# A three-stage attention kernel: causal maxima 16 steps ahead of the scores instead of 8, first scores among the last down products, and the common wait before stage three split up

**Profile.** How to read it: one execution, slowest core, us unless ns; L and a number is a source line. 1 busy time by engine, 2 the same in 40 slices (tenths; PEclk the granted TensorE clock), 3 DMA queues, 4 the chain that set the end, 5 groups by cost and what they waited for, 6 DMA issues and landing times.

```text
span 989.6 us, 17011 instructions
## 1 busy us (share of the span) xinstructions
PE 856.6 (87%) x5944; PEld 572.4 (58%) x5944; DVE 664.9 (67%) x1574; ACT 429.3 (43%) x624; POOL 237.2 (24%) x279
## 2 busy tenths in 40 slices
PE   3789989898758989887898999979999989999997
PEld 2568787787736878764654554435444445444444
DVE  5653847657577574756267588857888877878961
ACT  3331322323033232222243466535666655666775
POOL 3751725525144242422121011100101000000010
PEclk9799999899869999999768799959999979989999
DMA  9000000000121121231212112211212112111000
GB/s 307 2 0 2 0 2 0 1 1 1 57 93 65 64 82 61 93 123 57 80 56 76 36 61 63 61 33 55 63 37 69 56 41 63 42 42 42 1 2 23
DMA packets 26241, 49.81 MB, mean 50 GB/s; under 512 B 3312, under 2 KB 12272, under 8 KB 25376
## 3 DMA queue, kind: packets, MB, share of 16 engines
q1 hardware_dynamic: 26160, 48.72, 15.6%
HBM read 33.77 MB, written 14.81 MB: 49 GB/s over the span
## 4 chain that ended last, share of the span: by engine, by line
PE 59%; DVE 20%; issue 9%; ACT 4%; DMA 2%; POOL 2%; SPq 0%; DVEq 0%; ACTq 0%; POOLq 0%
PE bank L768 15%; PE bank L728 14%; PE bank L436 11%; PE pairB L436 5%; PE pairA L436 5%; DVE mxp L1165 5%; PE pairB L748 3%; PE pairA L748 2%; DMA qs<-mT 1%; PE bank L777 1%; DVE tg L1028 1%; DVE hr L1033 1%; DVE stat L940 1%; DVE xn L949 1%; DVE hr L1151 1%
## 5 line engine op out<-in xcount | busy, mean ns | idle before, releaser
L1165 DVE TENSOR_REDUCE mxp<-bank 128x1 f32<-128x512 f32 x384 | 243.3, 683 | 36.2 <-PE bank L728 35.1
L728 PE MATMUL bank<-ks,qs 48*128 48x512 f32 (+3 forms) x640 | 236.0, 438 | 34.2 <-DVE mxp L1165 12.8
L915 ACT ACTIVATE pr<-pairA 128x1024 f32<-128x1024 f32 (+1 forms) x160 | 150.3, 939 | 156.8 <-PE pairA L748 155.9
L728 PEld LDWEIGHTS bank<-ks,qs 48*128 48x128 f32 x640 | 112.4, 200 | 146.5 <-issue 137.4
L768 PE MATMUL bank<-pr,vv 128*32 128x256 f32 (+1 forms) x2304 | 181.1, 402 | 0.0
L1304 POOL TENSOR_SCALAR_AFFINE_SELECT pr<-pr 128x256 f32<-128x256 f32 x128 | 51.6, 408 | 459.7 <-ACT pr L915 459.4
L915 ACT ACTIVATE pr<-pairB 128x1024 f32<-128x1024 f32 (+2 forms) x160 | 136.0, 850 | 24.2 <-PE pairB L748 18.6
L1170 DVE CUSTOM_DVE_ANT_0 junk<-bank,cmask 128x128 bf16<-128x128 f32 (+3 forms) x256 | 117.4, 485 | 31.3 <-PE bank L728 30.3
L748 PE MATMUL pairA<-qs,ks 49*128 49x512 f32 (+1 forms) x320 | 106.5, 461 | 7.4 <-DMA qs<-mT 7.2
L768 PEld LDWEIGHTS bank<-pr,vv 128*32 128x32 f32 x2304 | 69.3, 115 | 71.9 <-issue 35.3
L748 PE MATMUL pairB<-qs,ks 49*128 49x512 f32 (+2 forms) x320 | 86.4, 402 | 3.4 <-ACT pr L915 2.5
(11 more groups left out here) (150 smaller groups left out, 1155.0 us busy)
## 6 DMA issues: line engine op xcount, KB each, us to landing
ks<-scr_k SPq DMA_DIRECT2D x16, 392.0 KB
scr_q<-qks SPq DMA_DIRECT2D x24, 256.0 KB
scr_k<-qks SPq DMA_DIRECT2D x24, 256.0 KB
qs<-scr_q SPq DMA_DIRECT2D x64, 96.0 KB
ks<-scr_k SPq DMA_DIRECT2D x16, 294.0 KB
ks<-scr_k SPq DMA_DIRECT2D x16, 196.0 KB
out_y<-yo SPq DMA_DIRECT2D x16, 128.0 KB, 1.7
ks<-scr_k SPq DMA_DIRECT2D x16, 98.0 KB
```

The lines of the kernel that those rows point to most:

```text
L728: pe.matmul(bank_of(step)[:, 0:w], qs[slot][rows, tiles(i)], k_stack(j, p)[rows, c * BLK:c * BLK + w], start=True, stop=True).then_inc(S[" ...
L915: act.activation(pr[:, g % 4, :, off:], gu[g % 2][:, :, off:], ACT.Exp, scale=QK_SCALE)\
L1165: dve.tensor_reduce(to, scores[:], AX_X, ALU.max).then_inc(S["mx_red"], 1)
```

**Timings so far.**

| what | value |
|---|---|
| median of 3 runs | 1000.89 us (992.25 to 1002.17) |
| the profiled execution's own time | 991.33 us |
| its span | 989.6 us |
| PE busy | 856.6 us (87%) |
| DVE busy | 664.9 us (67%) |
| ACT busy | 429.3 us (43%) |
| chain that ended last | PE 59%, DVE 20%, issue 9%, ACT 4%, DMA 2% |
| maxima on DVE, L1165 | x384, 683 ns each, 243.3 us |
| masked maxima on DVE, L1170 | x256, 485 ns each, 117.4 us |
| idle before maxima products, PE L728 | 34.2 us, most of it DVE mxp L1165, 12.8 us |
| idle before scores, PE pairA L748 | 7.4 us, DMA qs<-mT 7.2 us |

**Reference program.**

```python
x = L0_attn_x                                   # [1, 2048, 256]
xn = layernorm(x)
x = x + linear_attention(xn) + ffn_and_routed(xn)        # layer 0
xn = layernorm(x)
# layer 1: 16 heads of 16, latent of 64, causal
q = (xn @ W_q.T).reshape(b, s, 16, 16).transpose(0, 2, 1, 3)
c_kv = xn @ W_dkv.T
k = (c_kv @ W_uk.T) ...; v = (c_kv @ W_uv.T) ...
scores = jnp.einsum('bhqd,bhkd->bhqk', q, k)
scores = jnp.where(causal, -jnp.inf, scores)
attn = softmax(scores / sqrt(16))
ctx = jnp.einsum('bhqk,bhkd->bhqd', attn, v)
x = x + ctx @ W_o_w.T + W_o_b + ternary_ffn(xn)          # gate, up, down of 704
```

**Modification.** The four values of `LEADS` go from 8 to 16. Two of the first four scores stand ahead of the last block's first down product and two ahead of its second; before, one stood ahead of the second and three after `into3`. The step `into3` is gone: TensorE and ScalarE and VectorE no longer wait there for all of stage two. ScalarE waits for it ahead of its first `cx`, VectorE ahead of its first `ct`, and TensorE only waits for the halves of the output weights, ahead of `fb`. SyncE's wait for all of stage two ahead of the load of step 3 stays. Since `whole_plan` takes every maximum ahead of the first one of step 3 out of the list of stage three, the longer lead also moves some steps in it.

```diff
-LEADS = (8, 8, 8, 8)
+LEADS = (16, 16, 16, 16)
...
-    "into2": [("ones_set", 1), ("vv_set", 2)], "into3": [],
+    "into2": [("ones_set", 1), ("vv_set", 2)],
...
     for s in plan2:
+        if s == ("d1", b, 0):
+            plan += first[:2]
         if s == ("d1", b, 1):
-            plan.append(first[0])
+            plan += first[2:]
         plan.append(s)
         if s in hooks:
             plan += take(2)
         if s == ("v", b, 1):
             plan += take(len(head))
-    return stage1_plan() + plan + [("into3",)] + loads[EARLY:] + first[1:] + plan3
+    return stage1_plan() + plan + loads[EARLY:] + plan3
...
@@ tensor
-                elif kind == "into3":
-                    stage2_over(pe)
-                    wait(pe, "w2p_lo", ("w2p", 7))
...
                 elif kind == "fb":
                     _, j, i = step
                     wait(pe, "fin_lo", ("fa", j, i))
+                    wait(pe, "w2p_lo", ("w2p", 7))
...
@@ scalar
-                elif kind == "into3":
-                    stage2_over(act)
...
                     s = j * PAIRS + p
+                    if s == 0:
+                        stage2_over(act)
                     if s >= 2:
...
@@ vector
-                elif kind == "into3":
-                    stage2_over(dve)
...
                     prev = before(step, ("ct",))
+                    if not prev:
+                        stage2_over(dve)
                     if prev:
```

**Outcome.** The kernel now needs 1.1% more time.

The changed kernel takes 1000.21 us (median of 20 runs, 994.51 to 1011.7), against 989.98 us (20 runs, 983.79 to 1004.81) for the kernel before. The ratio is 1.0108, with a 95% interval of 1.0082 to 1.0134: slower by about 1%. The profiled execution has a span of 996.8 us, 7.2 us more than before.

The account below looks back on a forecast made before the run. In stage three TensorE was taken to bound most of the span, with VectorE's maxima close behind. Gains of 7, 5, 3 and 1 us less losses of 5 and 2 gave about 9 us less: 991 us, between 975 and 1008.

Parts of the forecast that it names:

- That is 1 us for each of some five steps, +5 us: In group 0 the longer lead asks for stacks about 3 us after their load, while landing took 4.2 us: 5 us lost.
- the strongest way to the other side: Stack waits keep TensorE at half clock through group 0, 3 us more for each of seven steps: about 1014 us; slower 0.21.
- Late rows of maxima, minus 7 us: Where the query group changes, negated maxima leave about 5 us sooner, covering most of both waits: 7 of 9.2 us saved.
- Half clock after them, minus 5 us: Half clock after the two late rows costs about 8 and 6 us; a good third goes, 5 us saved.
- Maxima that wait for a bank, minus 3 us: Of the 11.4 us for which maxima wait on a bank, perhaps 3 us go.
- First scores among the down products, minus 1 us: First scores placed among the down products fill some idle time, 1 us saved.
- the split wait, nothing: Leaving out the common wait brings nothing, since step 3's leading maxima still wait for the last down product.
- A longer end, plus 2 us: The end, where ACT's exponentials leave TensorE idle 7 of 33 us, begins eight maxima earlier: 2 us lost.

**Why the prediction was wrong.**

The forecast was 991 us, 9 to 10 us faster than the 1000.89 us known then, with 975 to 1008 us as its range. The time of 1000.21 us lies in that range, but the kernel before measured 989.98 us beside it, so the change went the other way: 1.0108 (1.0082 to 1.0134). The forecast was made against a median of three runs that lay 11 us above the one of twenty, and no chain of terms could mend that; but the sum of the terms was wrong by itself, minus 9 us where some 10 us were added. That the time fell into the range is luck, since the base was 11 us too high.

**The main cause** is the lead of the first query group. A stack of queries and keys (one for each step, that is each pair of heads in a group) can only be loaded when the scores four steps before are done, and with 16 maxima of lead TensorE asks for it one score after the load was sent, not four. It waited 0.5, 1.4 and 2.2 us for the stacks of steps 5, 6 and 7, and was granted half its clock, 0.50, in every window from 482 to 570 us. The kernel before was at 1.00 in 520 to 530 us and at 0.98 in 560 to 570 us. From the last product of stage two to the first output product, the stretch called group 0 here, the changed kernel took 98.5 us instead of 77.5 us. Four measurements carry this:

- With the lead of the first group alone back at 8 the ratio is 0.9962 (0.9897 to 1.0027).
- The long leads alone in the old kernel give 1.0119 (1.0072 to 1.0165).
- Leads of 8 with nothing but the loads of steps 4 to 8 sent later give 1.0203 (1.0124 to 1.0282), with 12.4 us of waits for stacks and half clock from 490 to 580 us. Such waits are enough without a longer lead.
- Leads of 16 with the loads of steps 4 to 8 sent early, so that no stack but that of step 3 is waited for, give 0.9996 (0.9935 to 1.0056). Without these waits the loss is gone in the timed runs, though group 0 still took 87.1 us in the one trace.

**The step that failed** is "That is 1 us for each of some five steps, +5 us". It is what the forecast put on waiting for stacks that had only just been sent for. The waits themselves were sized well: three of them, 4.1 us together. What they do to the clock was left out of the sum and put into the strongest way to the other side, that they "keep TensorE at half clock through all of group 0". That happened. 88 us at half clock do 44 us of full-clock work; the kernel before had about 48 us of half clock between 482 and 570 us, so the 40 us more cost about 20 us (an estimate from the windows' clock), and the group's loss was 21.0 us, of which seven maxima moved into the group are some 3 us. A term of 5 us was worth about 20. The 1014 us named for that case are 1.013 of the 1000.89 us they were set against, close to the measured 1.0108: this case came, and the forecast gave all ways to be slower by over 1% only 0.21.

**Late rows of maxima, minus 7 us.** Right as a mechanism: TensorE's waits for the rows of negated maxima (qs<-mT) went from 7.2 us to nothing.

**Half clock after them, minus 5 us.** The forecast took the late rows for the cause of the half clock at the two group changes. The trace of the kernel before does not bear that out, since the clock had fallen ahead of the waits. Its windows and the two products that waited:

```profile
536.00:541.00 5.00, 3.00 (x21) 1.18 (x23) 2.03 (x7) 0.27 (x1) 0.00 (x0) 0.55 0.37 116
...
630.00:640.00 10.00, 8.92 (x61) 4.33 (x64) 9.68 (x23) 5.82 (x7) 0.82 (x2) 0.95 0.20 61
640.00:650.00 10.00, 6.28 (x38) 2.67 (x30) 4.05 (x14) 1.25 (x3) 0.82 (x2) 0.50 0.28 80
```

```profile
540.78 0.80 PE L748 MATMUL pairA<-qs,ks 49*128 49x512 f32 x2 [1.80 <-DMA qs<-mT]
...
650.96 0.79 PE L748 MATMUL pairA<-qs,ks 49*128 49x512 f32 x2 [4.28 <-DMA qs<-mT]
```

By the means of 0.55 and 0.95 the clock fell at about 536.5 and 639 us; the waits began at about 539.0 and 646.7 us. The low stretches lasted to about 557 and 666 us, so half of them is 10 and 13 us, where the forecast had 8 and 6. The changed kernel has a low stretch at its start of group 2 too, 0.74 in 660 to 680 us, with no row waited for, and so has the kernel with leads of 16 and the loads of steps 4 to 8 sent early, from about 552 us and again from 650 us. What lowered the clock in these places stays open. So does whether part of the 5 us came. From 600 to 700 us the changed kernel was at half clock for 13.6 us and the one before for 27.2 us, by their windows, but the four other kernels with leads of 16 in the later groups range from 0 to 27.4 us, and the two others with leads of 8 have 30.6 and 30.8 us.

**Maxima that wait for a bank, minus 3 us.** Wrong way: from 11.4 to 15.4 us after 600 us. The products that turn the maxima waited 3.4 us less there, 0.7 instead of 4.1 us, so that the sum of both hardly changed. A longer lead changes when maxima stand, not VectorE's 0.68 us for each or the three banks that they share.

**First scores among the down products, minus 1 us, and the split wait, nothing.** Neither is told apart from zero: both alone gave 0.9968 (0.9907 to 1.0028). The scores moved away left TensorE a gap in another place, where it waits for the stack of step 3: 5.3 us in the changed kernel and 3.8 us with the order alone changed, against 0.6 us in the kernel before.

**A longer end, plus 2 us.** Right in sign, smaller: of the last 40 us of the span TensorE was idle for 7.8 us in the changed kernel and 7.2 us in the one before.

What the longer lead gains in the later groups stays open. From the first output product to the last the changed kernel took 416.7 us, the one before 427.5 us. About 3 us of this are the maxima moved into group 0, and the trace of the kernel before was at half clock for 17.2 us after 700 us, where no other trace is for more than 3.8 us. And single traces of kernels with leads of 16 there range from 410.7 to 421.6 us and those with 8 from 421.9 to 427.5 us, while in timed runs of the changed order leads of 8, 16, 16, 16 and of 8, 8, 8, 8 gave 0.9962 and 0.9968. A gain of a few us may be there; it was not resolved.

**What to carry to other kernels.**

A lead is only as long as its buffers allow. Before raising one, take for each group the step whose buffer is refilled, and count the work between the refill's release and its first use in the new order: where that falls under the time that the transfer takes to land (here about 4 us from the first issue), the lead turns into waits. Price such waits by the clock that goes with them: here 4.1 us of them went with a loss of 21.0 us in their group. When a lead is set for each group, raise it group by group. And before a wait is blamed for a stretch of half clock, look in narrow windows whether the clock fell ahead of it.

**What the runs showed of the hardware.**

With short waits TensorE stayed at half clock, 1.2 GHz, through all of group 0. In the changed kernel it was busy for 7.5 to 10 us of every 10 between 490 and 570 us, its longest wait there was 2.2 us, and full clock did not return for 90 us. With the long leads alone in the old kernel no wait for a stack was over 2.3 us, and the clock was 0.50 in every window from 482 to 580 us.

Nor did being busy bring the clock back soon. With leads of 16 and the loads of steps 4 to 8 sent early, after an idle stretch of 5.2 us, TensorE was busy for 10.00 us of 10 in the windows from 510 to 530 us and still at 0.50; it had full clock in 540 to 550 us. The Trainium skill, "TensorE: Matmul & The Clock Gate", section "What's actually happening", says that the default is the throttled state and that activity releases it. This trace agrees in that half clock follows the idle stretch; its release came only after some 40 us, nearly all of them busy. The Trainium skill tells on the same page, section "HAM oscillation — how this bites in real kernels", of waits for transfers after each of which the clock is low again. A trace agrees: with leads of 16 and only the loads up to step 7 sent early TensorE had full clock from about 518 us, waited 3.41 us for a stack until 531.73 us, and was at half clock from about 531 to 542 us.

The clock fell without such a wait too. In the kernel before it fell at about 639 us, and from 634 us to there TensorE waited for nothing longer than 0.4 us.

In the five kernels whose half clock did not last through group 0, its first stretch ended anywhere between about 509 and 531 us. Of the times, the kernel before spread from 983.79 to 1004.81 us with nothing changed, so differences under 1% needed many runs.
